# First scores of two heads in one step, four banks for them, two banks for second scores

## What was changed

Two heads, an even and an odd one, are handled in one step of first scores: two matmuls over 64 partitions each, with the even head in the upper row half of the array and the odd one in the lower, into two neighbouring banks. One maxima instruction reads both banks. First scores have two such pairs of banks (banks 0 to 3) where they had three single banks; second scores have two banks (4 and 5) where they had three. The value projection uses banks 4 to 7, where it had 3 to 6, and waits for the copy of the ranks in bank 7. Counts and places of other work in the loop follow.

```diff
-            def scores(p, h, c):
+            def scores(p, hp, c):
...
-                o = (n1 % 3) * 512
-                if n1 >= 3:
-                    e.wait_ge(v_mx, n1 - 2)
-                r = e.matmul(pp[:, o:o + w], qa_ht[:, h, q * 128:(q + 1) * 128],
-                             ka_ht[:, h, c * 512:c * 512 + w], start=True, stop=not last)
-                if last:
-                    r = e.matmul(pp[:, o + w - 128:o + w], i128b[:], tri[:, 0:128],
-                                 start=False, stop=True)
+                if n1 >= 2:
+                    e.wait_ge(v_mx, n1 - 1)
+                for s in range(2):
+                    o = (n1 % 2) * 1024 + s * 512
+                    rows = slice(s * 64, s * 64 + 64)
+                    r = e.matmul(pp[:, o:o + w], qa_ht[rows, hp * 2 + s, q * 128:(q + 1) * 128],
+                                 ka_ht[rows, hp * 2 + s, c * 512:c * 512 + w], start=True, stop=not last)
+                for s in range(2 if last else 0):
+                    o = (n1 % 2) * 1024 + s * 512 + w - 128
+                    r = e.matmul(pp[:, o:o + 128], i128b[:], tri[:, 0:128], start=False, stop=True)
                 r.then_inc(p_s1, 1)
                 n1 += 1
...
             def turned(half, p, h, c):
                 nonlocal n2
                 q = ORDER[p]
-                o = (3 + n2 % 3) * 512
-                if n2 >= 3:
-                    e.wait_ge(a_ex, n2 - 2)
+                o = (4 + n2 % 2) * 512
+                if n2 >= 2:
+                    e.wait_ge(a_ex, n2 - 1)
...
                         for c in range(max(n_ch(p), n_t)):
-                            if c < n_ch(p):
-                                scores(p, h, c)
-                                if h == 0 and p > 0 and c == n_ch(p) - 1:
+                            u = (h * n_ch(p) + c) // 2
+                            if c < n_ch(p) and (h * n_ch(p) + c) % 2 == 0:
+                                scores(p, u // n_ch(p), u % n_ch(p))
+                                if u == n_ch(p) - 1 and p > 0:
                                     max_rows(half, p - 1)
                             if c < n_t:
                                 turned(half, i, h, c)
...
-                o = 1536 + (b % 2) * 1024 + n * 512
+                if u == 3:
+                    e.wait_ge(v_rk, 1)
+                o = 2048 + (b % 2) * 1024 + n * 512
...
-                    e.reduce_max(cm_hc[:, p % 4, h, c:c + 1], pp[:, o:o + w], axis=AX.X).then_inc(v_mx, 1)
+                    e.reduce_max(cm_hc[:, p % 4, hp * 2:hp * 2 + 2, c],
+                                 pp[:, o:o + 1024].rearrange("p (s w) -> p s w", s=2)[:, :, 0:w],
+                                 axis=AX.X).then_inc(v_mx, 1)
```

More of the change, by code:

```diff
@@ L99 @@
 NUNIT = 8 * NBLK
-CH_HALF = sum(NH * n_ch(q) + 1 for q in range(NB))
+CH_HALF = sum(NH // 2 * n_ch(q) + 1 for q in range(NB))
 GR_HALF = sum(NH * n_ch(q) for q in range(NB))
@@ L224, in build_nc @@
         v_step = sem("v_step")
+        v_rk = sem("v_rk")
         v_var, v_xn, v_xb, v_gs = sem("v_var"), sem("v_xn"), sem("v_xb"), sem("v_gs")
@@ L296, in _ @@
                 for p in range(NB):
-                    e.wait_ge(v_mx, half * CH_HALF + groups_until(p, NH) + n_ch(p + 1) + p + 1)
+                    e.wait_ge(v_mx, half * CH_HALF + groups_until(p, NH) // 2 + n_ch(p + 1) + p + 1)
                     e.dma_start(mr_d[half * NB + p], mrow[:]).then_inc(d_mw, 16)
@@ L607, in max_rows @@
                 nonlocal n1
-                o = (n1 % 3) * 512
+                o = (n1 % 2) * 1024
                 e.wait_ge(v_nm, half * NB + p + 1)
-                e.wait_ge(v_mx, n1 - 2)
+                e.wait_ge(v_mx, n1 - 1)
                 e.transpose(pp[0:8, o:o + 128], nm[:, (p % 4) * 8:(p % 4) * 8 + 8],
@@ L699, in _ @@
                             if (half == 0 and ROUTE <= p and i < 0
-                                    and 6 + (n1 - n_route) * 26 // 72 > n_v and n_v < 2 * NB):
+                                    and 6 + (n1 - n_route) * 26 // 36 > n_v and n_v < 2 * NB):
                                 project_v(n_v)
@@ L887, in _ @@
                         e.wait_ge(p_v, b + 1)
-                        o = 1536 + (b % 2) * 1024
+                        o = 2048 + (b % 2) * 1024
                         e.copy(va_bh[:, b, :, 0:64],
@@ L1106, in route @@
                 e.wait_ge(p_rank, 1)
-                step(e.tensor_copy(rank[:], rank_ps))
+                e.tensor_copy(rank[:], rank_ps).then_inc(v_rk, 1)
+                e.wait_ge(v_rk, 1)
                 def col(i, w=8):
@@ L1178, in _, with maxima @@
             cm_hc = cmx[:].rearrange("p (s h c) -> p s h c", s=4, h=NH)
-            def maxima(p, h):
+            def maxima(p, hp):
                 nonlocal n1
@@ L1228, in _ @@
                         route()
-                    for h in range(NH):
+                    for hp in range(NH // 2):
                         if p < NB:
-                            maxima(p, h)
-                        if h == 0 and 0 < p <= NB:
+                            maxima(p, hp)
+                        if hp == 0 and 0 < p <= NB:
                             max_rows(half, p - 1)
-                        if h == 2 and i > 0:
+                        if hp == 1 and i > 0:
                             attended(half, i - 1, 1)
-                        if h == 6 and i >= 0:
+                        if hp == 2 and i >= 0:
                             attended(half, i, 0)
```

## The program it belongs to

```python
xn = _layernorm(x, axis=-1)
...
q = _apply_rotary(q, cos, sin)          # 16 heads of 64
k = _apply_rotary(k, cos, sin)
...
scores = jnp.einsum('bhqd,bhkd->bhqk', q, k) * scale
scores = jnp.where(causal[None, None], -jnp.inf, scores)
attn = jax.nn.softmax(scores, axis=-1).astype(v.dtype)
out = jnp.einsum('bhqk,bhkd->bhqd', attn, v)
...
x = x + _L0_attn_ref(xn, ...) + _L0_ffn_ref(xn, ...)
```

## Baseline

| what | value |
|---|---|
| time, median of 3 runs | 2149.45 us (2140.48 to 2149.78) |
| the profiled execution's own time | 2137.26 us |
| its span on the slowest core | 2135.4 us |
| TensorE matmul busy | 1854.8 us (87%) |
| VectorE busy | 1014.8 us (48%) |
| ScalarE busy | 712.8 us (33%) |
| maxima, line 1186, 640 instructions | 350.1 us, 601 ns each |
| exponentials, line 899, 640 instructions | 301.1 us, 540 ns each |
| first scores, line 598, 640 matmuls | 223.6 us, 364 ns each |
| share of the chain that ended last, maxima | 7% |

### One profiled run, no edit

One profiled execution on the slowest core, in us unless ns is written; L12 is line 12 of the kernel. 1 busy time (PEld: TensorE's weight loads), 2 busy tenths in 40 slices (PEclk: granted clock), 3 DMA queues, 4 the chain that ended last, 5 costly groups with the idle time before them and its releaser, 6 DMA issues.

```text
span 2135.4 us, 45311 instructions; the slowest of 8 cores (2106.6 to 2135.4 us)
## 1 busy us (share of the span) xinstructions
PE 1854.8 (87%) x18121; PEld 1301.0 (61%) x18121; DVE 1014.8 (48%) x1973; ACT 712.8 (33%) x1402; POOL 240.0 (11%) x353
## 2 busy tenths in 40 slices
PE   4897979999679998997899999999999899499860
PEld 3453437864247865786788888888888444244320
DVE  5777698638798832221122222222222456255544
ACT  2452238975148975332333323333333000000000
POOL 3001220000010000100101010101010000011105
PEclk9898999999699999999999999999999999799885
DMA  9882556679446568799797978788785578999998
GB/s 202 177 156 55 124 130 117 96 101 111 68 78 93 101 191 294 144 165 204 161 167 147 171 147 177 145 165 151 154 159 152 190 264 281 329 319 316 309 331 276
DMA packets 120925, 380.13 MB, mean 178 GB/s; under 512 B 13572, under 2 KB 39684, under 8 KB 113684
## 3 DMA queue, kind: packets, MB, share of 16 engines
q0 software_dynamic: 39024, 172.15, 47.3%
q1 hardware_dynamic: 58084, 133.77, 19.5%
q10 hardware_dynamic: 23616, 71.31, 9.9%
HBM read 444.52 MB, written 125.70 MB: 267 GB/s over the span
## 4 chain that ended last, share of the span: by engine, by line
PE 59%; DMA 22%; DVE 12%; issue 3%; ACT 2%; POOL 1%; SPq 1%; ACTq 0%; DVEq 0%; POOLq 0%
PE pp L778 19%; DMA hid_d<-hst 7%; DVE cmx L1186 7%; PE pp L782 7%; PE pp L817 6%; PE pp L550 4%; PE pp L637 4%; DMA out<-ya 4%; DMA yb<-y_d,slots 3%; PE pp L624 3%; PE pp L598 3%; PE pp L716 3%; PE pp L758 2%; PE pp L584 2%; DMA hq<-hid_d 2%
## 5 line engine op out<-in xcount | busy, mean ns | idle before, releaser
L778 PE MATMUL pp<-w,xgT 128*128 x4928 | 574.1, 273 | 1.0 <-DVE rs L1250 1.0
L778 PEld LDWEIGHTS pp<-w,xgT 128*128 128x128 bf16 x4928 | 468.8, 98 | 51.9 <-issue 1.5
L1260 DVE TENSOR_TENSOR hid<-sil,pp 128x256 bf16<-128x256 f32 x396 | 165.0, 421 | 619.3 <-ACT sil L934 619.3
L1186 DVE TENSOR_REDUCE cmx<-pp 128x1 f32<-128x512 f32 (+3 forms) x640 | 350.1, 601 | 78.9 <-PE pp L598 42.6
L899 ACT ACTIVATE pt<-pp 128x512 bf16<-128x512 f32 (+3 forms) x640 | 301.1, 540 | 145.0 <-PE pp L640 90.3
L817 PE MATMUL pp<-w,hq 128*128 x1232 | 280.4, 390 | 54.8 <-DMA w<-w_b 24.7
L934 ACT ACTIVATE sil<-pp 128x256 f32<-128x256 f32 x396 | 150.3, 386 | 433.1 <-PE pp L778 327.6
L598 PE MATMUL pp<-ka,qa 128*128 128x512 bf16 (+3 forms) x640 | 223.6, 364 | 58.5 <-DVE cmx L1186 38.7
L817 PEld LDWEIGHTS pp<-w,hq 128*128 128x128 bf16 x1232 | 121.5, 100 | 213.1 <-issue 79.4
L637 PE MATMUL pp<-qa,ka 128*128 128x128 bf16 x2176 | 217.6, 220 | 0.0
L624 PE MATMUL pp<-va,pt 128*128 128x65 bf16 x2176 | 172.4, 195 | 13.1 <-issue 8.2
(11 more groups left out here) (155 smaller groups left out, 1735.0 us busy)
## 6 DMA issues: line engine op xcount, KB each, us to landing
w<-w_l POOLq DMA_DIRECT2D x176, 512.0 KB, 16.7
w_b<-w_l POOLq DMA_DIRECT2D x44, 1024.0 KB, 11.4
w<-w_b ACTq DMA_DIRECT2D x34, 1024.0 KB, 13.9
hq<-hid_d SPq DMA_DIRECT2D x36, 768.0 KB, 9.4
hq<-hid_d SPq DMA_DIRECT2D x36, 640.0 KB, 8.6
hid_d<-hst SPq DMA_DIRECT2D x88, 256.0 KB, 11.3
y_d<-yac ACTq DMA_DIRECT2D x18, 1024.0 KB, 20.6
w<-w_b SPq DMA_DIRECT2D x10, 1024.0 KB, 22.3
```

Of the source, the lines that this page charges most:

```text
L778: r = e.matmul(pp[:, po:po + 256], xgT[:, xo:xo + 128], w12[c % 2][k][:, bass.ds(v, 256)], start=k == 0, stop=k == KC - 1)
L1186: e.reduce_max(cm_hc[:, p % 4, h, c:c + 1], pp[:, o:o + w], axis=AX.X).then_inc(v_mx, 1)
L1260: e.tensor_tensor(hid[n % 4][:].rearrange("p (j s) -> p j s", j=2)[:, 0:w, :], sil[n % 2][:].rearrange("p (j s) -> p j s", j=2)[:, 0:w, :] ...
```

## Forecast, written ahead of the run

It took about 165 us of attention as bound by VectorE and 235 us by ScalarE; 25 us gained against 33 us lost made 8 us slower, 2158 us, between 2122 and 2192, with 0.42 for slower by over 0.5%.

## On the chip

Slower: a run takes 2.1% more time than it did.

The change makes the kernel slower: the ratio of its time to that of the kernel before is 1.0212, with a 95% interval of 1.0178 to 1.0247. On 2142.58 us, the median of before, that is about 45 us (38 to 53). The profiled execution took 2189.38 us and another 2190.46; the listed median of 2236.97 us includes executions in which the cores of one die ran at a lower clock, and is not used.

What follows compares the result with a forecast made beforehand.

Steps and rivals of the forecast that it cites:

- One maxima instruction for two heads: VectorE-bound early attention stretches: saves some 0.2 us of 1.5 per pair, worth 13 us in one half, 7 in the other.
- Pairs in two row halves: First scores on TensorE: if both halves run at once, about 0.2 us less a pair, 5 us beside the value projection.
- a pair of first scores ahead of a refill: Refill of second scores in ScalarE-bound stretches: more than about 0.2 us lost where a pair stands ahead; no size given.
- The third bank: ScalarE-bound late attention: two banks lose 0 or 0.05 us behind full chunks, about 0.2 behind narrow ones; 33 us lost.
- The way named for the other side: Late attention: ScalarE's turnaround suffices for two banks, 5 us lost, maxima give 30, ending at 2124 us; no own chance.

## Review

### Why the prediction was right in its direction and wrong in size

The prediction had 8 us of loss in its sum and 2158 us; about 45 us of loss were measured, and 2189 us. Three of its steps failed. One maxima instruction for two heads was to gain 20 us, and 2.9 came. Pairs in two row halves were to gain 5 us beside the value projection, and that stretch lost 5.9. And a pair of first scores ahead of a refill stood in it without a size, where the pairs cost about 18 us. The main cause of the measured outcome is the loss of the third bank for second scores, with pairs of first scores that stand in front of a refill on top of it. With two banks for second scores as the only edit, the two late stretches of attention (from block 4 of the first half and block 5 of the second to the last exponential of the half) grew from 237.9 to 271.3 us (+33.4) and the kernel took 25 us more (ratio 1.0115, 1.0072 to 1.0158). With the pairs as well, but on full-row operands, they grew to 288.9 (+17.6 more) and the kernel took 42 us more (1.0198). With the whole change they were 292.5 us and the kernel 45 us slower.

**The third bank.** The step was that a bank is refilled while ScalarE works on the other, that the refill takes 0.54 us with its handovers, and that this loses nothing or 0.05 us behind a full exponential and 0.2 us behind a narrow one: 33 us in all. The mechanism held, and by the table below the loss was 0.01 to 0.04 us behind a full exponential and 0.14 to 0.19 behind a narrow one. That the total of 33 us came out is in part luck: it was worked out as 0.3 us on a head of 2 us, and the 184 heads of the late stretches lost 0.18 us each on 1.29. The table gives the time from one exponential's start to the next, in the late stretches, by what went before: was the exponential before it narrow, and did TensorE have a first score to do right ahead of this refill? It is worked out from the start times in the traces and the order of the program, as the mean over eight cores, with the number per core.

| | no first score ahead, full | no first score ahead, narrow | first score ahead, full | first score ahead, narrow |
|---|---|---|---|---|
| before | 0.491 (192) | 0.309 (56) | 0.563 (168) | 0.455 (80) |
| two banks only | 0.533 (192) | 0.499 (56) | 0.574 (168) | 0.597 (80) |
| the change, full-row operands | 0.529 (292) | 0.531 (80) | 0.759 (68) | 0.738 (56) |
| the change | 0.528 (292) | 0.532 (80) | 0.790 (68) | 0.774 (56) |

With two banks the pace behind a narrow exponential is nearly that behind a full one, 0.50 against 0.53 us: the round of a bank sets it, and not ScalarE. The way named for the other side, a turnaround short enough for two banks, would have needed a round under two short turns, and a round takes 1.09 us (a refill of 0.40 and an exponential of 0.60 us, with their handovers). That ScalarE is idle in this time was shown by making the narrow exponentials full-width: it cost 17.0 us with three banks and 6.0 with two.

**What the step left without a size.** The prediction said that more is lost where a pair of first scores stands ahead of the refill, and gave it nothing. This is the term that was missing. With two banks a single first score ahead of the refill adds 0.04 us behind a full exponential and 0.10 behind a narrow one (0.574 against 0.533, 0.597 against 0.499). It holds TensorE for 0.245 us, and nearly fits into the time in which TensorE waits anyway. Here is a place of the kernel with two banks only (core 0), with a first score and then a refill:

```profile
418.94 0.10 PEld L598 LDWEIGHTS pp<-ka,qa 128*128 128x128 bf16 x1
418.96 0.38 PE L598 MATMUL pp<-ka,qa 128*128 128x512 bf16 x1
419.24 0.23 PEld L637 LDWEIGHTS pp<-qa,ka 128*128 128x128 bf16 x4 [0.20 <-ACT pt L899]
419.24 0.40 PE L637 MATMUL pp<-qa,ka 128*128 128x128 bf16 x4
419.38 1.02 DVE L1186 TENSOR_REDUCE cmx<-pp 128x1 f32<-128x512 f32 x2 [1.08 <-PE pp L598]
419.42 0.22 PEld L624 LDWEIGHTS pp<-va,pt 128*128 128x128 bf16 x4
419.48 0.28 PE L624 MATMUL pp<-va,pt 128*128 128x65 bf16 x4
419.57 0.10 PEld L598 LDWEIGHTS pp<-ka,qa 128*128 128x128 bf16 x1
419.60 0.27 PE L598 MATMUL pp<-ka,qa 128*128 128x256 bf16 x1
419.60 0.10 PEld L601 LDWEIGHTS pp<-tri_s,i128b 128*128 128x128 bf16 x1
419.68 1.68 ACT L899 ACTIVATE pt<-pp 128x512 bf16<-128x512 f32 x3 [0.21 <-PE pp L637]
```

The first score at 418.96 is over before ScalarE lets the refill go at 419.24, so it cost nothing. A pair holds TensorE for 0.45 to 0.49 us and doesn't fit. In the trace after the change ScalarE is done with a bank at 403.44 us, and its refill starts at 403.61, when TensorE comes out of a pair begun at 403.29. A pair adds 0.26 and 0.24 us in 124 places, 68 x 0.262 + 56 x 0.242 = 31 us, where the 248 single ones add 168 x 0.041 + 80 x 0.098 = 15. The difference of 16 us is most of the 21 us between two banks alone and the whole change. Another cause can be set aside: that TensorE stood waiting for a free bank for first scores, with the refill behind it. In both late stretches after the change it never stood idle for more than 0.15 us ahead of a first score, on any core. Whether a third bank would hide a pair wasn't tried: four banks for pairs, three for second scores and two for attended values are nine, and there are eight.

**The maxima.** The step was that one reduction for two heads saves 0.2 us of 1.5 a pair, 20 us in the early stretches. It failed. The duration was right (1,220 ns), but durations aren't the pace. Back to back, the maxima of before and of after on VectorE (core 0):

```profile
173.21 4.26 DVE L1186 TENSOR_REDUCE cmx<-pp 128x1 f32<-128x512 f32 x7
```

```profile
177.22 3.49 DVE L1193 TENSOR_REDUCE cmx<-pp 128x2 f32<-128x1024 f32 x3 [0.53 <-PE pp L607]
```

Seven single ones in 4.26 us are 0.61 us each, 1.22 a pair; three double ones in 3.49 us are 1.16 each. The saving is 0.06 us, not 0.2: the prediction took 1.36 us from durations, which overlap at their ends, and added a handover that wasn't paid. The early stretches gained 2.9 us in place of 20.

**The row halves.** The step was that two heads at once relieve TensorE of 0.2 us a pair. They do run at once: in the trace after the change the two matmuls of a pair start 3 ns apart. But TensorE loses time on entering and on leaving the row halves. At the full clock the step from a value matmul to a first score is 0.029 us with full rows and 0.124 with row halves, and from a full first score to second scores 0.216 and 0.319 us. So a pair holds TensorE for 0.124 + 0.003 + 0.319 = 0.446 us, and two ordinary ones for 2 x (0.029 + 0.216) = 0.49. The gain is 0.04 us, and with full-row operands in its place the kernel took the same time within the intervals (1.0198 and 1.0212). With row halves and no partner, one head at a time, the kernel of before took 7.3% more. From one 64-row first score to the next on the same row half the step is 0.216 us, as with full rows, so the loss lies in the change of rows. The Trainium skill, TensorEngine Tiling (Array Packing), section Tiling Modes, says that a change of the tiling mode drains the array; these traces agree, with 95 ns on the way in and 103 ns on the way out. The Trainium skill, TensorE: Matmul & The Clock Gate, Part 3 on packing small matmuls, has tiles in different row groups start about 4 ns apart; the 3 ns here agree.

**The value projection** was to gain 5 us and lost 5.9 (90.3 to 96.2 us up to the first exponential). It isn't the row halves, since the change with full-row operands has 96.5 us, and it isn't the two banks, since two banks alone have 90.6. It comes with the pairs and their banks; how was not settled.

**What came back.** The start of the second half got 6.3 us shorter, but it did so in every kernel whose first half ended later (21.5, 21.7, 21.7, 23.5, 23.6 and 24.3 us in the others). It waits for the row maxima to go through memory, so it may be other transfers that were out of the way by then; that is only argued. Behind attention the kernel takes 8.8 us more than before, 2.3 with two banks alone and 5.5 with full-row pairs; this also stays open.

### What to carry to other kernels

Count a ring of banks by its round: refill, handover, use, handover. If two turns of the user aren't clearly longer than the round, the last spare bank pays for every short turn and for every burst of other work that stands ahead of a refill, and the size of that burst matters more than its total. Take the pace of short instructions from their pitch in a row of them, not from their durations. Row halves of the array cost 0.2 us here for going in and out; one pair between full-row matmuls gains 0.04 us of 0.49. Several pairs in a row would share that cost, which no run tried.

### What the hardware showed that was not expected

- Going from full-row matmuls to 64-row ones and back costs 95 ns and 103 ns at the full clock, while two 64-row matmuls in the two row halves start 3 ns apart.
- With 64-row first scores the granted clock stayed low though TensorE was busy: 0.50 at 49.86 of 50 us busy with single ones, 0.69 with pairs (41.84 us busy), where the same pairs on full rows had 0.97 at 35.88 us busy. Where VectorE set the pace, the pairs lost nothing by it (163.3 us against 162.5).
